# A recurrence in 128 steps: where the running sums of h stay, and who places them

## The diff under test

h's running sums stay in PSUM. TensorE first writes the offset of 12 into banks 0 and 1 with a one-row bf16 product, and accumulates the sums on it. ScalarE writes h's +guess stream straight from the bank with the offset taken off, and the first half of the -guess stream; GpSimd writes the second half of that. VectorE writes the difference of neighbouring sums into the PSUM banks in which the products are then accumulated, so that the four identity products of h are gone; h's products are 8 of 512 columns in place of 16 of 256. h's upper diagonals all go to GpSimd, four lower ones stay on ScalarE and four go to GpSimd; x's lower diagonals go from ScalarE to GpSimd. The order of the folds changes: x in two halves of four rows, both ahead of h's.

```diff
-REST_BANKS_H, REST_BANK_X = (2, 3, 0, 1), 6
+REST_BANKS_H, REST_BANK_X = (2, 3), 6
...
+        offset16 = sb("offset16", [1, D + BANK], BF16)
...
+            pool.memset(offset16[:, 0:D], 1.0)
+            pool.memset(offset16[:, D:], OFFSET)
...
-            def place_sums(n, halves, counts):
-
-                for half in halves:
-                    rows = slice(4 * half, 4 * half + 4)
-                    src = guess[n][:, rows, 1:]
-                    pool.wait_ge(guessed[n], counts[half])
-                    pool.tensor_tensor(adds[n][:, rows, :, 1], src,
-                                       offset[:, 0:1].unsqueeze(2).to_broadcast([P, 4, D]), ALU.add)
-                    ins = pool.tensor_scalar(adds[n][:, rows, :, 2], src, -1.0, OFFSET, ALU.mult, ALU.add)
-                    ins.then_inc(sum_placed[n], 1)
+            def place_sums_x(half, count):
+                rows = slice(4 * half, 4 * half + 4)
+                src = guess_x[:, rows, 1:]
+                pool.wait_ge(guessed, count)
+                pool.tensor_tensor(adds[1][:, rows, :, 1], src,
+                                   offset[:, 0:1].unsqueeze(2).to_broadcast([P, 4, D]), ALU.add)
+                pool.tensor_scalar(adds[1][:, rows, :, 2], src, -1.0, OFFSET, ALU.mult, ALU.add).then_inc(
+                    sum_placed[1], 1)
+
+            def diagonal(n, d, half, values, done):
+                rows = slice(4 * half, 4 * half + 4)
+                pool.tensor_tensor(diag[n][:, d, rows, :], eye[:].unsqueeze(1).to_broadcast([P, 4, D]),
+                                   values.unsqueeze(2).to_broadcast([P, 4, D]), ALU.mult).then_inc(done, 1)
+
+            def lower_x(m, half):
+                return x_part[1][:, m, 4 * half:4 * half + 4] if isinstance(m, int) else x_part[1][
+                    :, bass.ds(m, 1), 4 * half:4 * half + 4].rearrange("p a n -> p (a n)")
 
             def at_step(m):
                 return xT[:, bass.ds(m, 1), :].rearrange("p a n -> p (a n)")
             pool.wait_ge(xT_sb, 2)
             for half in range(2):
                 triangle(1, xT[:, 0, :], half, tri_x)
-            place_sums(1, (0, 1), (1, 2))
+            pool.wait_ge(x_split, 1)
+            for half in range(2):
+                diagonal(1, 1, half, lower_x(0, half), diag_x_ready[1])
+            place_sums_x(0, 1)
+            place_sums_x(1, 2)
             for half in range(2):
                 triangle(1, xT[:, 1, :], half, tri_x)
+            pool.wait_ge(rest_ready[1], 1)
+            diagonal(1, 1, 0, lower_x(1, 0), diag_x_ready[1])
             with pool.Fori(0, T) as t:
                 this, two = value(pool, t + 1), value(pool, 2 * t)
                 counts = [value(pool, two + n) for n in (1, 2, 3, 4)]
+                around, beyond = (value(pool, (t + n) % T) for n in (1, 2))
                 pool.wait_ge(h_static, this)
                 triangle(0, h_now[:], 1, tri_h_second)
                 pool.wait_ge(split_h, this)
-                pool.tensor_tensor(diag[0][:, 0, NB // 2:NB, :], eye[:].unsqueeze(1).to_broadcast([P, NB // 2, D]),
-                                   part[:, 0, NB // 2:NB].unsqueeze(2).to_broadcast([P, NB // 2, D]),
-                                   ALU.mult).then_inc(diag_second_h, 1)
+                for half in range(2):
+                    diagonal(0, 0, half, part[:, 0, 4 * half:4 * half + 4], diag_upper_h)
                 pool.tensor_copy(hT[:, bass.ds(t, 1), :].rearrange("p a n -> p (a n)"), h_now[:]).then_inc(h_ready, 1)
-                place_sums(0, (0,), counts[0:2])
-                pool.tensor_tensor(diag[0][:, 1, 6:NB, :], eye[:].unsqueeze(1).to_broadcast([P, 2, D]),
-                                   part[:, 1, 6:NB].unsqueeze(2).to_broadcast([P, 2, D]),
-                                   ALU.mult).then_inc(diag_last_h, 1)
-                place_sums(0, (1,), counts[0:2])
+                diagonal(0, 1, 1, part[:, 1, 4:8], diag_lower_h[1])
+                pool.wait_ge(guess_placed, counts[1])
+                pool.tensor_tensor(adds[0][:, 4:8, :, 2], adds[0][:, 4:8, :, 1],
+                                   signs[:, 1:2].unsqueeze(2).to_broadcast([P, 4, D]), ALU.mult).then_inc(minus_placed[1], 1)
+                pool.wait_ge(rest_ready[1], counts[1])
+                diagonal(1, 1, 1, lower_x(around, 1), diag_x_ready[1])
 
                 pool.wait_ge(x_scanned, this)
-                place_sums(1, (0, 1), counts[2:4])
+                place_sums_x(0, counts[2])
+                place_sums_x(1, counts[3])
+                pool.wait_ge(rest_ready[1], counts[2])
+                diagonal(1, 1, 0, lower_x(beyond, 0), diag_x_ready[1])
                 for half in range(2):
                     triangle(1, at_step(value(pool, t + 2)), half, tri_x)
...
-            def lower_h(n):
-                return act.activation(diag[0][:, 1, n, :], eye[:], ACT.Copy, scale=part[:, 1, n:n + 1])
-
-            def diagonals_x(m_step, half, d):
+            def lower_h():
+                for n in range(4):
+                    ins = act.activation(diag[0][:, 1, n, :], eye[:], ACT.Copy, scale=part[:, 1, n:n + 1])
+                ins.then_inc(diag_lower_h[0], 1)
+
+            def diagonals_x(m_step, half):
                 for m in range(4 * half, 4 * half + 4):
-                    scale = x_part[d][:, m_step, m:m + 1] if isinstance(m_step, int) else x_part[d][:, bass.ds(m_step, 1), m]
-                    ins = act.activation(diag[1][:, d, m, :], eye[:], ACT.Copy, scale=scale)
-                if d:
-                    ins.then_inc(diag_x_ready, 1)
-
-            def take_sums(n, half, count):
-
-                act.wait_ge(sum_ready[n], count)
-                act.activation(guess[n][:, 4 * half:4 * half + 4, 1:],
-                               bank[:, SUM_BANK_X if n else half, :].rearrange("p (n k) -> p n k", k=D), ACT.Identity,
-                               bias=offset[:, 1:2], scale=1.0).then_inc(guessed[n], 1)
-
-            def place_rests(n, counts, first, last):
-
-                rows_ = NB // len(counts)
-                for m in range(first, last):
-                    act.wait_ge(rest_ready[n], counts[m])
-                    rows = slice(rows_ * m, rows_ * m + rows_)
-                    src = bank[:, REST_BANK_X if n else REST_BANKS_H[m], 0:rows_ * D].rearrange("p (n i) -> p n i", n=rows_)
-                    act.copy(adds[n][:, rows, :, 0], src).then_inc(rest_placed[n], 1)
+                    scale = x_part[0][:, m_step, m:m + 1] if isinstance(m_step, int) else x_part[0][:, bass.ds(m_step, 1), m]
+                    ins = act.activation(diag[1][:, 0, m, :], eye[:], ACT.Copy, scale=scale)
+                ins.then_inc(diag_x_ready[0], 1)
+
+            def take_sums_x(half, count):
+                act.wait_ge(sum_ready[1], count)
+                act.activation(guess_x[:, 4 * half:4 * half + 4, 1:],
+                               bank[:, SUM_BANK_X, :].rearrange("p (n k) -> p n k", k=D), ACT.Identity,
+                               bias=offset[:, 1:2], scale=1.0).then_inc(guessed, 1)
+
+            def place_guess_h(half, count):
+
+                act.wait_ge(sum_ready[0], count)
+                act.activation(adds[0][:, 4 * half:4 * half + 4, :, 1], bank[:, half, :].rearrange("p (n k) -> p n k", k=D),
+                               ACT.Identity, bias=offset[:, 0:1], scale=1.0).then_inc(guess_placed, 1)
+
+            def place_minus_h(count):
+
+                act.wait_ge(diff_ready, count)
+                act.activation(adds[0][:, 0:4, :, 2], bank[:, 0, :].rearrange("p (n k) -> p n k", k=D),
+                               ACT.Identity, bias=offset[:, 1:2], scale=-1.0).then_inc(minus_placed[0], 1)
+
+            def place_rests_x(half, count):
+                act.wait_ge(rest_ready[1], count)
+                act.copy(adds[1][:, 4 * half:4 * half + 4, :, 0],
+                         bank[:, REST_BANK_X, :].rearrange("p (n i) -> p n i", i=D)).then_inc(rest_placed[1], 1)
+
+            def place_rests_h(half, count):
+                act.wait_ge(rest_ready[0], count)
+                for m in range(2):
+                    rows = slice(4 * half + 2 * m, 4 * half + 2 * m + 2)
+                    act.copy(adds[0][:, rows, :, 0],
+                             bank[:, REST_BANKS_H[half], 2 * m * D:2 * m * D + 2 * D].rearrange(
+                                 "p (n i) -> p n i", i=D)).then_inc(rest_placed[0], 1)
 
             act.wait_ge(in_x, 64)
             act.wait_ge(rnn_const, 2)
             act.wait_ge(x_split, 1)
             for half in range(2):
-                diagonals_x(0, half, 0)
-                diagonals_x(0, half, 1)
-                take_sums(1, half, half + 1)
-            place_rests(1, (1, 2), 0, 2)
-            diagonals_x(1, 0, 0)
-            diagonals_x(1, 0, 1)
+                diagonals_x(0, half)
+                take_sums_x(half, half + 1)
+            place_rests_x(0, 1)
+            place_rests_x(1, 2)
+            diagonals_x(1, 0)
```

(178 more changed lines are left out.)

## What the kernel has to compute

```python
# x: [8, 128, 128]; h0 = cond_1024: [8, 128]
xw = jnp.einsum('ntd,dh->nth', x, Wx) + b
def step(prev_h, xw_t):
    next_h = jnp.tanh(xw_t + prev_h @ Wh)
    return next_h, next_h
_, hs = jax.lax.scan(step, h0, jnp.swapaxes(xw, 0, 1))      # 128 steps
...                                  # latent attention on hs, added to x
...                                  # a gated scan, then 6 layers of local attention and MLP
```

## Where the time went without the edit

| | |
|---|---|
| median of three runs | 3485.22 us (3483.38 to 3495.51) |
| the profiled execution | 3494.39 us, its span 3492.2 us |
| busy over the span | PE 84%, DVE 83%, ACT 69%, POOL 75% |
| the 128 steps | about from 20 us to 2128 us of the span; one step repeats every 16.46 us |
| busy in 1000 to 1500 us | PE 406.93, DVE 467.13, ACT 371.89, POOL 405.84 of 500 us |
| granted TensorE clock there | 1.00 |

### One profiled run, no edit

How to read it: one execution, slowest core, us unless ns; L and a number is a source line. 1 busy time by engine, 2 the same in 40 slices (tenths; PEclk the granted TensorE clock), 3 DMA queues, 4 the chain that set the end, 5 groups by cost and what they waited for, 6 DMA issues and landing times.

```text
span 3492.2 us, 60815 instructions
## 1 busy us (share of the span) xinstructions
PE 2949.2 (84%) x14887; PEld 2000.2 (57%) x14887; DVE 2899.3 (83%) x8319; ACT 2393.0 (69%) x5656; POOL 2607.6 (75%) x2800
## 2 busy tenths in 40 slices
PE   5888888888888888888888888978999999999997
PEld 3445445445545544544554555765777677777776
DVE  5999999999999999999999997336777877777775
ACT  5777777777777777777777775336666666666665
POOL 7888888888888887888888885008778777787773
PEclk9999999999999999999999998879999999999998
DMA  1000000000000000000000002000010101000000
GB/s 32 0 0 0 0 0 0 0 0 0 0 0 0 0 0 0 0 0 0 0 0 0 0 0 70 1 1 1 0 35 0 35 0 35 0 3 31 0 0 7
DMA packets 21861, 21.97 MB, mean 6 GB/s; under 512 B 6335, under 2 KB 19397, under 8 KB 21061
## 3 DMA queue, kind: packets, MB, share of 16 engines
q1 hardware_dynamic: 21828, 21.55, 1.9%
HBM read 21.02 MB, written 0.52 MB: 6 GB/s over the span
## 4 chain that ended last, share of the span: by engine, by line
PE 54%; DVE 16%; ACT 15%; issue 10%; POOL 3%; ACTq 1%; DVEq 0%; SPq 0%; DMA 0%; POOLq 0%
PE bank L1298 13%; PE bank L1322 8%; PE bank L1331 7%; PE bank L1332 6%; ACT diag_x L698 6%; ACT qkv_w L716 4%; PE bank L1303 3%; DVE rot_s L1211 3%; DVE qk L987 3%; PE bank L1549 3%; ACT w L705 2%; DVE rot_c L1211 2%; DVE ss L1214 2%; PE bank L1627 2%; PE bank L1601 2%
## 5 line engine op out<-in xcount | busy, mean ns | idle before, releaser
L993 DVE TENSOR_REDUCE bank<-qkv_w 128x2 f32<-128x766 f32 (+2 forms) x1024 | 925.3, 946 | 28.8 <-ACT qkv_w L716 28.8
L716 ACT COPY qkv_w<-bank 128x256 f32<-128x256 f32 (+1 forms) x770 | 480.0, 623 | 550.3 <-PE bank L1298 547.3
L698 ACT ACTIVATE diag_x<-eye,X 128x128 fp32r<-128x128 f32 x2072 | 630.5, 390 | 0.0
L1298 PE MATMUL bank<-diag_h,w_part 128*128 128x256 f32 x2048 | 495.5, 354 | 0.0
L581 POOL TENSOR_TENSOR qkv_w<-w,offset 128x512 f32<-128x512 f32 x256 | 331.3, 1294 | 156.8 <-ACT w L705 156.8
L1322 PE MATMUL bank<-qk,eye 128*128 128x256 f32 x1024 | 331.1, 405 | 98.0 <-DVE qk L987 98.0
L651 POOL TENSOR_TENSOR qk<-rot_c,rot_s 128x512 f32<-128x512 f32 x192 | 256.5, 1336 | 209.4 <-DVE rot_s L1211 209.4
L1331 PE MATMUL bank<-b,eye 128*128 128x512 f32 x516 | 277.8, 620 | 128.8 <-ACT qkv_w L716 128.8
L1298 PE MATMUL bank<-diag_x,w_part 128*128 128x512 f32 x1032 | 386.0, 495 | 0.0
L1298 PEld LDWEIGHTS bank<-diag_h,w_part 128*128 128x128 f32 x2048 | 335.0, 190 | 88.3 <-issue 61.2
L581 POOL TENSOR_TENSOR qkv_w<-b,offset 128x512 f32<-128x512 f32 x258 | 269.0, 1043 | 89.4 <-DVE bank L993 75.4
(11 more groups left out here) (235 smaller groups left out, 6883.8 us busy)
## 6 DMA issues: line engine op xcount, KB each, us to landing
qkv_w<-in_L_ffn_Wqkv SPq DMA_DIRECT2D x6, 1536.0 KB
o_w<-in_L_ffn_Wo SPq DMA_DIRECT2D x6, 512.0 KB
w<-in_L_ffn_W SPq DMA_DIRECT2D x6, 341.0 KB
b<-in_L_ffn_b SPq DMA_DIRECT2D x6, 341.0 KB
w<-in_L_ffn_W SPq DMA_DIRECT2D x6, 128.0 KB
x_tok<-in_x SPq DMA_DIRECT2D x1, 512.0 KB
masks<-in_masks SPq DMA_DIRECT2D x1, 512.0 KB, 3.5
out<-o_fin SPq DMA_DIRECT2D x1, 512.0 KB, 3.2
```

What stands on the lines that cost most here:

```text
L698: ins = act.activation(diag[1][:, d, m, :], eye[:], ACT.Copy, scale=scale)
L716: act.copy(adds[n][:, rows, :, 0], src).then_inc(rest_placed[n], 1)
L993: return dve.tensor_reduce((sum_h, sum_x)[n][:, a:b], chain[n][:, a:b, 0:LINKS], AX_X, ALU.add)
L1298: return pe.matmul(dst, w_part[:, n, w], diag[n][:, d, a:b, :].rearrange("p n k -> p (n k)"), start=start, stop=stop)
```

## A guess before measuring

VectorE was taken to bound the 128 recurrent steps: 16.46 - 0.65 - 0.89 - 0.2 - 0.1 = 14.6 us, taken as 14.75 for collisions, saving 218 us. Forecast 3267 us, range 3230 to 3335.

## Measured

New time over old: 0.9703, so faster.

| | before | changed |
|---|---|---|
| median | 3484.4 us | 3383.16 us (3380.58 to 3385.93) |
| ratio to before | | 0.9703 [0.9681, 0.9724] |
| one step of the recurrence | 16.46 us | 15.66 us |
| PE, DVE, ACT, POOL busy over the span | 84, 83, 69, 75% | 83, 83, 64, 77% |

The kernel is 3% faster; 0.80 us a step times 128 is 102 us, the whole difference. The forecast of 3267 us, and its range from 3230 to 3335, lay too low.

The account below looks back on a forecast made before the run.

Parts of the forecast that it names:

- taking the diagonals off VectorE saves 0.65: In each recurrent step, h's upper diagonals (0.68) with a small upper copy leave VectorE, about 0.65 us net of overlap.
- the wait of 0.89 vanishes: VectorE's 0.89 us wait per step for ScalarE's guess should vanish, the guess being placed first on ScalarE.
- the differences save 0.2: VectorE's two differences per step, 0.69 and 1.07, were estimated at 0.75 each using PSUM, saving 0.2 us in all.
- the estimate of 0.75 for the pair: Estimated time of each VectorE difference reading and writing PSUM, with its little column: 0.75 us.
- Fewer folds save 0.1: Two VectorE folds fewer per step, at about 0.08 us of start-up, save 0.1 us.
- The second part of the kernel: The part outside the 128 recurrent steps, claimed to be untouched by the change.
- GpSimd, ScalarE and TensorE did not become the pace: Per step, GpSimd about 14.2 us, ScalarE's ring 14.2, TensorE's second x half near 14.5: all close under 14.6.
- the twelve that were counted: GpSimd's list per step: twelve full passes of 0.9 to 1.04 us and one or two waits, about 14.2 us.
- The strongest way to the other side: GpSimd's passes stretch from 1.04 to 1.55 us; five such give a 16.7 us step, kernel 3515 us; slower 0.04.
- the 14.6 of the sum: Step time in us after taking 0.65, 0.89, 0.2 and 0.1 from 16.46.
- the 14.75 that was taken: Step time in us finally predicted, above the sum of 14.6; 1.7 saved in each of 128 steps, 218 us.
- the 0.15 on top of the sum: Allowance per step for likely collisions between engines, taking the step from 14.6 to 14.75 us.

## Afterwards

### Why the prediction was wrong

**What the outcome comes from.** The forecast was 3267 us and the changed kernel takes 3383. It is 101 us faster than before, 0.80 us in each of 128 steps, because VectorE no longer stands still for 0.89 us while ScalarE works off x's diagonals ahead of h's guess. The difference of the guesses, reading PSUM, does not collide with GpSimd; that keeps this gain, since the two differences take what they took (1.62 us for 1.60). Against that stand two new idle times of VectorE, 0.51 and 0.26 us. With four of ScalarE's x diagonals moved to GpSimd alone, the kernel before fell to 0.9855 of its time: the wait went, but VectorE's subtraction of two SBUF tensors then started 0.05 us behind a GpSimd pass and took 1.55 us instead of 0.69. With its subtrahend read from PSUM as well it took 0.69 beside a GpSimd pass that kept its 1.05, and the kernel fell to 0.9571, further than the whole change (0.9703). So these two parts carry the gain, and the rest of the change costs about 46 us on balance. That last kernel leaves out an offset in the operand from PSUM, so it shows a time and is not one to be used. It still had its four identity products on TensorE; what their removal is worth alone was not tried.

This collision agrees with the Trainium skill, "SBUF — State Buffer", "Who interferes with whom": a VectorE instruction with two SBUF inputs contends with a GpSimd instruction that reads SBUF, the lock on the shared ports is exclusive and the order of issue decides who blocks, and a VectorE instruction with at most one SBUF input outside the two-port modes does not contend. The traces show each part of it, VectorE's time given first: 0.69 and 1.55 with VectorE first, 1.55 and 1.05 with GpSimd first, 0.69 and 1.05 with one input in PSUM.

**Step that failed: taking the diagonals off VectorE saves 0.65.** It saved 0.09. From the end of the h scan to the first fold VectorE needs 1.74 us before and 1.65 after, although 0.68 us of work is gone. The turn of VectorE's loop lies in that stretch, and it had been done under the long diagonal operation; now nothing long covers it and VectorE idles for 0.51. The row ahead of it in the old profile had no idle time, so it looked free. With the diagonals put back on VectorE the kernel lost only 14 us, not the 87 of their length; with the turn moved under the 1.76 us fold, in the same order of operations, the gap was gone, a step took 0.51 less and the kernel gained 71 us. The Trainium skill, "Perfetto Trace Analysis", "DVE / Act Engine Instruction", says that the sequencer goes on to the next instruction once one is in the queue; this agrees with the turn costing nothing under a long operation, and 0.51 behind short ones that wait for each other.

**Step that half failed: the wait of 0.89 vanishes.** It did, as ScalarE comes to the guess in time. But 0.26 came back in front of h's first fold: TensorE did both halves' upper products ahead of the first half's lower ones, so the first rest came late. With the products done half by half the wait was gone and the kernel was 49 us faster.

**Step mis-sized: the differences save 0.2.** They take 1.62 us where they took 1.60. An operation of 508 columns from PSUM and SBUF into PSUM takes 0.83, or 0.74 from its start to the next, and the small operation for the first column ahead of it 0.07 more; the estimate of 0.75 for the pair was too low. The saving was also counted from lengths, 0.69 and 1.07, where from start to start the two had taken 1.60.

**Steps that held.** Fewer folds save 0.1 (7.22 to 7.12). The second part of the kernel hardly moved: from the end of the last tanh to the end of the profiled execution it is 1342 us before and 1336 after. GpSimd, ScalarE and TensorE did not become the pace at 15.66, nor at 14.81 in the kernel with both idle times removed. GpSimd's list holds thirteen full passes, not the twelve that were counted, but it still waits 2.15 of 15.66 us and 1.29 of 14.81. The strongest way to the other side, GpSimd's passes stretched to 1.55, did not come: the change takes the two-input differences off VectorE beside which one had stretched.

The sum: 1.84 was forecast and 0.80 measured. The difference of 1.04 is 0.56 for the diagonals (0.51 of it the turn), 0.26 for the new wait and 0.22 for the differences. With both idle times removed together the kernel takes 3278 us, a step of 14.81, beside the 14.6 of the sum and the 14.75 that was taken. That it comes so near is partly chance: the 0.15 on top of the sum was meant for collisions, and what stands there is the 0.22 of the differences.

### What to carry to other kernels

An operation that is taken off the pacing engine saves its length only if nothing was hidden under it. Before counting it, ask what the engine's sequencer does there, above all at the turn of a loop, and put the turn under the longest operation of the body. When two engines are released by the same event, look at which starts first and where both read: one operand moved from SBUF to PSUM was worth 0.8 us a step here (16.08 to 15.27). In a list of products, finish the piece that the next engine folds first.

### What the runs showed of the hardware

- A turn of VectorE's loop, with its ten register values and the clearing of a semaphore, costs 0.51 us when only short dependent operations (0.17 us each) stand ahead of it, and nothing that the trace shows behind an operation of 0.68 or 1.76 us.
- VectorE and GpSimd held each other up when VectorE read two tensors from SBUF: behind a VectorE operation of 0.69 us a GpSimd pass of 1.04 took 1.55, and behind a GpSimd pass of 1.05 us the operation of 0.69 took 1.55. Which of the two it was hung on 0.04 to 0.05 us in their starts.
- The changed kernel's difference, PSUM and SBUF in and PSUM out, took 0.83 for 508 columns; a difference with PSUM and SBUF in and SBUF out took 0.69 for 512. The first also reads its SBUF input with a stride of three elements, so that the runs do not tell which of the two makes it longer.
